# A gated cross-attention and ternary FFN block on one core: where the first products wait, when one low part is made, and how the folded weights are loaded

**Profile.** How to read it: one execution, slowest core, us unless ns; L and a number is a source line. 1 busy time by engine, 2 the same in 40 slices (tenths; PEclk the granted TensorE clock), 3 DMA queues, 4 the chain that set the end, 5 groups by cost and what they waited for, 6 DMA issues and landing times.

```text
span 1204.0 us, 18646 instructions
## 1 busy us (share of the span) xinstructions
PE 1177.5 (98%) x5793; PEld 745.0 (62%) x5859; DVE 1031.8 (86%) x2123; ACT 869.6 (72%) x928; POOL 306.5 (25%) x313
## 2 busy tenths in 40 slices
PE   9998999999999999999999999999999999999997
PEld 7655566656656666666556656656665666566653
DVE  4888888888989888888998888888899888888876
ACT  4876767767877777677877766776787777677764
POOL 3231222222442212222432222222244222222200
PEclk9999999999999999999999999999999999999999
DMA  9796445444444464344444455443444444444432
GB/s 360 249 291 159 101 99 101 114 100 98 96 107 101 107 180 109 95 104 104 100 98 100 113 149 124 105 108 94 100 109 100 98 98 116 100 98 96 98 66 58
DMA packets 286269, 144.60 MB, mean 120 GB/s; under 512 B 254510, under 2 KB 254894, under 8 KB 283685
## 3 DMA queue, kind: packets, MB, share of 16 engines
q1 hardware_dynamic: 286240, 144.32, 47.3%
q10 hardware_dynamic: 4, 0.00, 0.0%
HBM read 57.86 MB, written 24.35 MB: 68 GB/s over the span
## 4 chain that ended last, share of the span: by engine, by line
PE 83%; DVE 8%; issue 3%; ACT 3%; DMA 3%; POOL 0%; SPq 0%; DVEq 0%; ACTq 0%; POOLq 0%
PE gu_ps L1008 33%; PE o_ps L978 18%; PE s_ps L66 16%; PE y_ps L1022 15%; DVE half_max L1257 1%; DMA w_down<-in_wu_t 1%; DVE staged L1251 1%; DMA planes_t<-planes 1%; DMA staged<-in_wd_t 1%; PE gu_ps L1068 1%; PE gu_ps L1135 0%; DVE w_up L1392 0%; ACT x_marked L813 0%; ACT staged L744 0%; DVE probs L1229 0%
## 5 line engine op out<-in xcount | busy, mean ns | idle before, releaser
L1008 PE MATMUL gu_ps<-w_up,xq_t 128*128 128x512 bf16 x1024 | 242.2, 379 | 0.0
L1008 PE MATMUL gu_ps<-w_gate,xq_t 128*128 128x512 bf16 x952 | 227.6, 381 | 14.2 <-DVE staged L1251 8.6
L1022 PE MATMUL y_ps<-w_down,hq_t 128*128 128x512 bf16 x1008 | 228.0, 379 | 1.4 <-DMA hq_t<-staged 1.3
L978 PE MATMUL o_ps<-v_sb,pt_high 128*128 128x512 f32 (+1 forms) x640 | 213.9, 415 | 2.5 <-DVE pt_low L1240 2.5
L1251 DVE TENSOR_TENSOR staged<-staged,gu_ps 128x1024 f32<-128x1024 f32 x128 | 155.6, 1215 | 62.9 <-ACT staged L750 62.9
L66 PE MATMUL s_ps<-a_sb,xf_high 128*128 128x308 f32 x1024 | 187.3, 305 | 0.0
L1008 PEld LDWEIGHTS gu_ps<-w_up,xq_t 128*128 128x128 bf16 x1024 | 100.2, 98 | 121.4 <-issue 0.8
L610 POOL TENSOR_TENSOR rstd<-var_eps,neg_half 128x1 f32<-128x1 f32 x128 | 96.1, 750 | 308.2 <-DVE var_eps L1216 269.8
L1022 PEld LDWEIGHTS y_ps<-w_down,hq_t 128*128 128x128 bf16 x1008 | 98.4, 98 | 120.9 <-DMA hq_t<-staged 1.7
L787 ACT ACTIVATE staged<-staged,h_scale 128x1024 f32<-128x1024 f32 x126 | 137.9, 1141 | 46.4 <-DVE h_scale L1271 46.1
L1008 PEld LDWEIGHTS gu_ps<-w_gate,xq_t 128*128 128x128 bf16 x1016 | 94.1, 98 | 123.6 <-issue 10.4
(11 more groups left out here) (142 smaller groups left out, 1440.9 us busy)
## 6 DMA issues: line engine op xcount, KB each, us to landing
xf_sb<-in_x_feat SPq DMA_DIRECT2D x64, 256.0 KB, 2.7
x_sb<-in_x_tok SPq DMA_DIRECT2D x64, 256.0 KB, 2.9
y<-staged SPq DMA_DIRECT2D x64, 256.0 KB, 2.1
staged<-in_wg_t SPq DMA_DIRECT2D x4, 1024.0 KB, 9.4
staged<-in_wd_t SPq DMA_DIRECT2D x4, 1024.0 KB, 7.6
folded<-a_scr SPq DMA_DIRECT2D x3, 1232.0 KB, 5.9
v_scr<-x SPq DMA_DIRECT2D x12, 256.0 KB, 2.6
folded<-v_scr SPq DMA_DIRECT2D x3, 1024.0 KB, 7.7
```

Of the source, the lines that this page charges most:

```text
L978: last = nc.tensor.matmul(o_ps[:, :], pt[0:rows, P * c:P * (c + 1)], v_sb[0:rows, v, c, :], start=(c == 0 and pt is pt_high and v == 0), s ...
L1008: last = nc.tensor.matmul(target[:, q, :], xq_t[:, s.par(0), c, :], w[:, c, cols], start=(c == 0), stop=(c == DC - 1))
L1022: last = nc.tensor.matmul(y_ps[:, :], hq_t[:, c, :], w_down[:, c, :], start=(c == 0), stop=(c == FC - 1))
```

**Starting point.**

- time, median of 3 (lowest, highest): 1204.14 us (1202.28, 1205.39)
- profiled execution, its span: 1205.75 us, 1204.0 us
- busy share PE, PEld, DVE, ACT, POOL: 98%, 62%, 86%, 72%, 25%
- chain that ended last: PE 83%, DVE 8%, issue 3%, ACT 3%, DMA 3%
- mean granted clock of TensorE: 0.997
- TensorE's step of a later tile, by the chain: 17.28 us
- TensorE's starts: first gate product, attention of tile 1, of tile 2, gate product after it: 88.67, 93.41, 112.05, 120.85 us
- idle time of TensorE's products that a wait ended, 80 to 120 us: 1.2, 2.5, 1.8, 0.5 us
- the same, 120 to 1180 us: 6.3 us in six waits, the longest 1.8 us
- loads of the folds: issue, time to landing (keys, values): 103.8, 436.2, 713.8 us; 5.9 and 7.7 us

**Reference program.**

```python
# x: 4 x 2048 x 512; ctx: 4 x 77 x 384; 8 heads of 64; FFN 512 -> 2048 -> 512, float32
x = x + tanh(g_xattn) * attention(layernorm(x), ctx, Wq, Wk, Wv, Wo, bo)   # softmax over 77 keys
x = x + tanh(g_ffn) * ffn(layernorm(x))

def ffn(x):
    g, u = bitlinear(x, w_gate), bitlinear(x, w_up)
    return bitlinear(square(relu(g)) * u, w_down)
def bitlinear(x, w):      # 8-bit rows times ternary weights
    return act_quant(x) @ weight_quant(w).T
def act_quant(x):         # per row
    s = 127 / clip(max|x|, 1e-5);  return clip(round(x * s), -128, 127) / s
def weight_quant(w):      # one scale for the whole matrix
    s = 1 / clip(mean|w|, 1e-5);   return clip(round(w * s), -1, 1) / s
```

**Change tried.** Four things change. Two small products of per-row scalars on VectorE take the second operand as a per-partition scalar instead of a tensor. The first gate product waits for the gate's ternary pieces alone, and the waits for the up pieces and for the last eviction of the folded values stand ahead of the first up product. VectorE makes tile 2's low part in the step of tile 0, ahead of the last ternary piece of w_down, instead of at the head of the next step. And the loads of a batch's folds are issued in two portions: the keys' and the values' one tile apart, the keys' one tile earlier than before in batches 2 and 3, the values' one tile later in batch 1.

```diff
--- before.py
+++ after.py
@@ -396,12 +396,15 @@
         with nc.Block() as block:
             @block.sync
             def _(sp):
-                def load_folded(b):
+                def load_keys(b):
 
                     sp.wait_ge(a_split_done, DC * b)
                     for n in range(A_RING):
                         sp.wait_ge(a_stored[n], 16 * len(range((BATCH - 1) * DC)[n::A_RING]))
                     sp.dma_start(a_raw, a_scr[b]).then_inc(a_loaded, 16)
+
+                def load_values(b):
+
                     sp.wait_ge(v_split_done, KC * b)
                     for n in range(V_OUT_RING):
                         sp.wait_ge(v_stored[n], 16 * len(range((BATCH - 1) * KC)[n::V_OUT_RING]))
@@ -542,12 +545,19 @@
                 for o in range(QUAD):
                     step(Step(sp, 0, o))
                     if o == 0:
-                        load_folded(1)
+                        load_keys(1)
+                    if o == 1:
+                        load_values(1)
                 with sp.Fori(1, BATCH - 1) as b:
-                    with sp.Fori(1, BATCH_QUADS + 1) as j:
+                    with sp.Fori(1, BATCH_QUADS) as j:
                         for o in range(QUAD):
                             step(Step(sp, (b - 1) * BATCH_QUADS + j, o, SP_VALUES))
-                    load_folded(b + 1)
+                    for o in range(QUAD):
+                        step(Step(sp, b * BATCH_QUADS, o, SP_VALUES))
+                        if o == 2:
+                            load_keys(b + 1)
+                        if o == 3:
+                            load_values(b + 1)
                 with sp.Fori(QUADS - 2 * BATCH_QUADS + 1, QUADS - 1) as k:
                     for o in range(QUAD):
                         step(Step(sp, k, o, SP_VALUES))
@@ -983,12 +993,7 @@
                 def gate_up(s, n):
                     if s.opens(0) and n == 0:
 
-                        for m in range(2):
-                            for p in range(PIECES):
-                                wait(pe, weight_stage[m][p], DONE)
-
                         wait(pe, a_taken, (BATCH - 1) * DC)
-                        wait(pe, vo_taken, (BATCH - 1) * KC)
                     if n == 0:
 
                         wait(pe, xq_turned, s.turns(0))
@@ -998,6 +1003,13 @@
                         wait(pe, hidden_done[1 - n], s.count(n))
                     for m, w, done in ((0, w_gate, gate_done), (1, w_up, up_done)):
                         target = gu_ps[:, m, :, :]
+                        if s.opens(0) and n == 0:
+
+                            for p in range(PIECES):
+                                wait(pe, weight_stage[m][p], DONE)
+                            if m == 1:
+
+                                wait(pe, vo_taken, (BATCH - 1) * KC)
                         if at_end:
 
                             pe.wait_ge((shifted, relu_done[0])[m], TILES)
@@ -1305,9 +1317,9 @@
                 def hidden_unit_scale(s, d):
 
                     wait(dve, rstd2_done, s.through(d))
-                    nc.vector.tensor_tensor(x_top_n[:, :], x_top[:, :], rstd2[:, :], ALU.mult).then_inc(top_n_done, 1)
+                    nc.vector.tensor_scalar(x_top_n[:, :], x_top[:, :], rstd2[:, 0:1], None, ALU.mult).then_inc(top_n_done, 1)
                     wait(dve, top_n_done, s.through(d))
-                    nc.vector.tensor_tensor(x_top_sq[:, :], x_top_n[:, :], x_top_n[:, :], ALU.mult).then_inc(top_sq_done, 1)
+                    nc.vector.tensor_scalar(x_top_sq[:, :], x_top_n[:, :], x_top_n[:, 0:1], None, ALU.mult).then_inc(top_sq_done, 1)
                     wait(dve, top_sq_done, s.through(d))
                     nc.vector.tensor_scalar(hidden_scale[:, s.par(d):s.par(d) + 1], x_top_sq[:, :], x_top_n[:, 0:1],
                                             hidden_unit[:, 0:1], ALU.mult, ALU.mult).then_inc(hidden_scale_done, 1)
@@ -1432,7 +1444,7 @@
                     last.then_inc(wq_centred, 1)
 
                 def step(s):
-                    if s.has(1):
+                    if s.has(1) and not s.opens(1):
                         probs_low(s, 1)
                     if s.has(-2) and not s.opens(TILES):
                         finish(s, -2)
@@ -1457,6 +1469,7 @@
                         top_half(s, 0)
                     if s.opens(0):
                         hidden_half(s, 1)
+                        probs_low(s, 2)
                         ternary(2, 3, w_down)
                     if s.has(1):
                         hidden_unit_scale(s, 1)
```

**After the run.** About level: a run takes 0.32% less time than it did.

The changed kernel takes 1199.52 us (median of 9 runs, 1197.72 to 1201.34) against 1202.91 us before (median of 9, 1202.17 to 1205.64): ratio 0.9968, 95% interval 0.996 to 0.9976, so 3.4 us between the medians. The profiled execution took 1198.77 us, its span 1197.0 us. That of before was a long one of its kind, 2.8 us over the median of the nine, so 7.0 us lie between the two traces and only half of that between the kernels. The profiled execution of the changed kernel is a short one: of its nine executions three ran with a mean granted clock of 1.000 (1197.72 to 1198.90 us), the profiled one among them, and six with 0.998 or 0.999 (1199.05 to 1201.34 us), the median among those.

A forecast was written before the change was run, and what follows sets the result against it. The prediction took TensorE to bound the kernel, with gains only where it idles. Its terms 1.2 + 2.8 + 1.8 = 5.8 us led from 1204.1 to 1198.4 us; it predicted 1198.2 us, range 1195.8 to 1201.2.

The forecast's parts named there:

- add perhaps 0.1 us a tile, off the path: VectorE's small operations in scalar form: a cost of perhaps 0.1 us a tile, off the path, no term in the sum.
- TensorE repeats its step from the second tile on with no idle time: From the second tile on: TensorE repeats a 17.28 us step without idling, so only its few idle places can be won.
- the first gate product's wait: Tile 0: the 1.19 us wait for ScalarE's last eviction of the values vanishes when moved to the up product, 1.2 us.
- tile 2's early low part: Ahead of the second tile's attention: made before the last ternary piece, it ends a 2.49 us wait; gain 2.8 us.
- hangs on TensorE and shifts with it: Tile 0 after the first gate product: everything that follows moves earlier with TensorE, keeping the 1.2 us.
- a better clock in the first gate product: First gate product: a better granted clock would add up to 1.5 us of gain, outside the sum.
- The loads in two portions: Folds' loads, 2.2 MB, at 718 us: two portions a tile apart about halve each transpose's delay, fitting the slack; 1.8 us.
- What was feared most: Six load portions: each delays a transpose, 1.8 us each, early gains lost, about 1213 us; chance of slower 0.02.

The follow-up runs named there:

- the one with the shorter chain: The changed kernel with the lower clip of w_down's ternary pieces left out on VectorE: 1197.62 us, ratio 0.9957 against the kernel before.

**Why the time was forecast well and the reasons were not.**

**The main cause.** The gain of 3.4 us is almost wholly that of writing two one-column products on VectorE with a per-partition scalar instead of a second tensor. Alone that took the kernel from 1203.45 to 1200.48 us (ratio 0.9973, 0.9963 to 0.9983); with it taken out of the changed kernel again, 1202.81 us were left against 1203.6 before (ratio 0.9992, 0.9982 to 1.0003). Once in each of three batches the tensor forms ran beside three subtractions of GpSimd and took 0.95 and 1.20 us, until one of GpSimd's operations ended, instead of 0.15 and 0.16. They stand ahead of the hidden half on VectorE, the one that frees TensorE's buffer, and TensorE waited 0.99, 1.00 and 0.98 us. That GpSimd's subtractions beside them are the reason, and not the form alone, was shown by starting the subtractions later with the tensor forms kept: the longest products fell to 0.154 and 0.163 us and the three waits went (the kernel became 3.3 us slower, as TensorE now waited 1.67 us a batch for the late subtractions). In scalar form the longest were 0.207 and 0.216 us, with the subtractions beside them.

The Trainium skill, page "SBUF — State Buffer", section "SBUF: two separate sides", states that VectorE and GpSimd share one pair of ports under an exclusive lock: a GpSimd operation, or one of VectorE in a two-port mode or (against a GpSimd operation that reads SBUF) with two SBUF inputs, whichever starts first, has the pair for the whole instruction, and the other fully blocks. The trace agrees: of two operations on the same 128 values, the one with two tensor inputs stood until GpSimd's subtraction was through (it ended at 349.58 us, the subtraction at 349.55) and the one with a tensor and a scalar did not (0.20 us). The ports themselves are not seen in any run here.

**The step that failed: the scalar forms "add perhaps 0.1 us a tile, off the path".** The 0.1 us was right in 61 tiles and beside the point. It goes by the median of the two products (0.149 and 0.159 us); the same rows of the trace of before give a longest of 0.947 and 1.199 us. The forecast also said that TensorE repeats its step from the second tile on with no idle time. The waits of TensorE after 120 us came to 6.3 us in six places, and the one of 1.8 us alone was made a term; the three of 1.0 us, a batch apart, were passed over. They were worth 3.0 us.

**The start: 4.0 us were forecast (1.2 for the first gate product's wait, 2.8 for tile 2's early low part), and nothing was measured.** With these two changes alone the kernel took 1203.59 us against 1203.45 (ratio 1.0001). Both waits vanished. The first step that failed was that all that follows in tile 0 "hangs on TensorE and shifts with it": with times taken from the start of the last fold product, the attention of tile 1 came at 5.30 us instead of 5.35 and the first half of tile 1 at 17.76 instead of 17.88, because TensorE now waited 0.75 us for VectorE's low part of tile 1, which had not been on its way before. Of the 1.2 us 0.1 was left. Tile 2's early low part did what was forecast at first: tile 1's second half came 2.9 us earlier (29.8 to 30.0 us instead of 32.8). What failed was to stop adding there. The next gate product waits for VectorE's second hidden half, at the end of a chain of ScalarE and VectorE that was already nearly as late as TensorE before: TensorE now stood 2.1 to 2.2 us in front of it, and 0.3 to 0.6 us were left. That this chain decides was shown by leaving out VectorE's lower clip of w_down's ternary pieces, 0.69 us each (which changes the output): the interval from the last fold product to the steady state fell from 139.5 to 138.0 us. The 1.5 us that a better clock in the first gate product was to add on top were no gain of the change either: the granted clock of 0.52 there belonged to one execution, and three others with the old order had full clock in that place. (The fall in tile 2's attention was in all four, and its 1.5 us were won back, only to end in the same waits for VectorE.) And the new wait of 2.1 us can cost a fall of the clock itself: in two of three traces with the new start it fell to about half behind that wait and made the interval 141.0 us instead of 139.5, against 139.9 with the old start. The executions without such a fall in their mean clock were the shorter ones: 1197.72 to 1198.90 us against 1199.05 to 1201.34 in the changed kernel.

**The loads in two portions: 1.8 us were forecast, about 0.8 were measured,** with an interval that reaches nothing (alone 1202.14 us, ratio 0.9993, 0.9983 to 1.0002). The mechanism was right: the slowest transpose of the probabilities landed in 5.4 us instead of 9.2 and TensorE's wait behind it went. The size was taken from one execution, where the wait was 1.82 us; in three other traces with the loads in one piece it was 0.31 to 0.38 us. (A batch's loads are 2.5 MB by the profile, 1232, 1024 and 210 KB; the forecast's 2.2 MB leave out the last.) What was feared most, that each of the six portions would hold up a transpose for 1.8 us, did not come: in the four traces with portions TensorE waited at no boundary.

**The sum.** 1.2 + 2.8 + 1.8 = 5.8 us were forecast, 3.4 measured, which the range held. The terms were wrong in more than their size: 4.0 us that were given back, 1.0 too much for the loads, and 3.0 us of the scalar forms left out. What the terms measured adds up to 3.8 us (0, 0.8 and 3.0). The forecast time also started from 1204.14 us, the median of three executions, where nine gave 1202.91: 1.2 us of the nearness are that. That 1198.2 lay near 1199.52 is luck, errors that cancel.

**What to carry to other kernels.**

Look at the longest of a group of small operations, not only at its mean or median: here one-column operations that usually took 0.15 us and three times 1 us stood behind another engine, and in scalar form, which a per-partition operand allows, they did not. A wait that recurs once a batch is a term of the sum even at 1 us. When a wait of the busiest engine is taken away, go on to the next buffer it needs and ask when the other engines' chain frees that one; and take a wait or a clock from several executions before it is priced.

**What the runs showed of the hardware that was not expected.**

- The two one-column products in tensor form on VectorE took up to 0.95 and 1.20 us beside GpSimd's subtractions of 1.25 us, and up to 0.154 and 0.163 us without them; in scalar form they took at most 0.207 and 0.216 us in all three traces that have it.
- The hindrance goes both ways: with the subtractions moved beside larger operations, VectorE's took 1.23 us instead of 0.8 and 0.7 us, and two subtractions took 3.08 us instead of 2.5.
- After a wait of 2.5 or 2.6 us ahead of tile 2's attention the granted clock was low in all four traces with the old start (0.58 from 112.05 to 115.50 us in that of before). After a wait of 2.1 to 2.2 us it fell twice (0.56 with the start's changes alone, 0.58 with the tensor forms back, windows of 3.6 to 3.9 us) and stayed at 1.00 three times, once in the changed kernel and twice in the one with the shorter chain. After the wait of 1.8 us at tile 1's first gate product it stayed at 1.00 in all seven traces that have it. TensorE had been at 2.4 GHz before each of them.
- Executions of one kernel spread over 2.8 to 3.7 us in sets of nine or ten. In the traces the last fold product starts anywhere from 86.1 to 89.2 us, so part of the spread is there before the first tile.
